# Second-layer and projection products as four strips of 32 stationary columns, the projection moved up in its step

## The edit

`outputs` and `project` hand each 128-column stationary tile to the array as four matmuls of 32 stationary columns, each writing 32 partitions of the result; all four use the same moving operand. `project` is moved in its step from behind the gate and turn pieces to ahead of `outputs`. The first `hidden` of a step stays ahead of both.

```diff
+            def strips(out, kept, moved, start, stop):
+
+                for j in range(P // BLOCK):
+                    rows = slice(BLOCK * j, BLOCK * (j + 1))
+                    last = nc.tensor.matmul(out[rows], kept[:, rows], moved, start=start, stop=stop, skip_group_check=True)
+                return last
+
...
                 for t in range(TILES):
-                    last = nc.tensor.matmul(bank_h[:, t * P:(t + 1) * P], o_in[rows, t * P:(t + 1) * P], proj_t[rows, :],
-                                            start=True, stop=True)
+                    last = strips(bank_h[:, t * P:(t + 1) * P], o_in[rows, t * P:(t + 1) * P], proj_t[rows, :], True, True)
                 last.then_inc(proj_made, 1)
...
                 for t in (2 * side, 2 * side + 1):
-                    last = nc.tensor.matmul(made[:, t * P:(t + 1) * P], hid[:, m, t * P:(t + 1) * P], w_out[:, m, :],
-                                            start=(m == 0 and t == (2 * side if job.ends else 0)), stop=(m == HT - 1),
-                                            skip_group_check=True)
+                    last = strips(made[:, t * P:(t + 1) * P], hid[:, m, t * P:(t + 1) * P], w_out[:, m, :],
+                                  m == 0 and t == (2 * side if job.ends else 0), m == HT - 1)
...
                 for job, m in tiles[:at_once]:
                     hidden(job, m)
+                for job in JOBS:
+                    if not job.first and job.project == step:
+                        project(job)
                 for job in JOBS:
                     for i in range(2 * HT):
                         if job.outs[i] == step:
                             outputs(job, i)
...
                     if job.gate == step:
                         gate(job)
-                for job in JOBS:
-                    if not job.first and job.project == step:
-                        project(job)
```

## The program it belongs to

```python
def ffn(x):                                   # x: tokens x 128
    coef = top2_gates(sigmoid(x @ gate.T))    # 8 experts
    lat = x @ fc1_w.T
    routed = sum(coef[e] * (relu2(lat @ w1[e].T) @ w2[e].T) for e in experts) @ fc2_w.T
    shared = relu2(x @ up_w.T) @ down_w.T     # 512 hidden columns
    return routed + shared

def attn(x):                                  # 16 heads of 8
    q, k, v = heads(x @ qkv_w.T); q, k = rope(q), rope(k)
    w = softmax(q @ k.T * SCALE + alibi)      # every query sees every key
    return (w @ v) @ proj_w.T + proj_b

x = x + 0.5 * ffn(layernorm(x))
x = x + attn(layernorm(x))
x = x + 0.5 * ffn(layernorm(x))
```

## Baseline

| what | before |
|---|---|
| device time, median of 3 | 751.51 us (750.61 to 752.77) |
| span of the profiled execution | 751.8 us |
| instructions | 14135 |
| TensorE matmul busy, records | 702.1 us (93%), 5396 |
| TensorE weight loads busy | 378.7 us (50%) |
| ScalarE busy | 541.7 us (72%) |
| VectorE busy | 439.2 us (58%) |
| chain that ended last, on TensorE / ScalarE / VectorE | 71% / 16% / 5% |
| chain, weighted sums `f_acc` L1064 | 19% |
| chain, exponentials L1437 | 14% |
| chain, second layer `f_bank_o` L1202 | 14% |
| chain, scores L1043 | 13% |

### Profiler output for the unedited kernel

How to read it: one execution, slowest core, us unless ns; L and a number is a source line. 1 busy time by engine, 2 the same in 40 slices (tenths; PEclk the granted TensorE clock), 3 DMA queues, 4 the chain that set the end, 5 groups by cost and what they waited for, 6 DMA issues and landing times.

```text
span 751.8 us, 14135 instructions
## 1 busy us (share of the span) xinstructions
PE 702.1 (93%) x5396; PEld 378.7 (50%) x5396; DVE 439.2 (58%) x1164; ACT 541.7 (72%) x469; POOL 203.1 (27%) x174
## 2 busy tenths in 40 slices
PE   4997999999999999999999999999998999998986
PEld 3885554355445544455545445454453444542575
DVE  4568354855865857568477483465455444435544
ACT  3676477867777778778786787777877878778514
POOL 1114312433332332332323323223122222221310
PEclk8798599999999999999999999999999999999999
DMA  8013402121064331115123102042322000010100
GB/s 261 1 29 112 147 25 74 48 89 37 9 197 95 89 90 33 49 44 130 27 61 89 51 19 86 19 98 48 104 48 63 3 4 20 13 47 20 37 16 19
DMA packets 41005, 46.07 MB, mean 61 GB/s; under 512 B 9186, under 2 KB 27210, under 8 KB 40802
## 3 DMA queue, kind: packets, MB, share of 16 engines
q1 hardware_dynamic: 39058, 43.70, 21.1%
q10 hardware_dynamic: 1872, 1.39, 0.6%
HBM read 25.48 MB, written 19.32 MB: 60 GB/s over the span
## 4 chain that ended last, share of the span: by engine, by line
PE 71%; ACT 16%; DVE 5%; issue 4%; POOL 1%; POOLq 0%; DVEq 0%; ACTq 0%
PE f_acc L1064 19%; ACT weights L1437 14%; PE f_bank_o L1202 14%; PE f_scores L1043 13%; PE f_bank_h L1014 12%; PE f_bank_h L1096 2%; PE f_bank_c L1180 2%; PE f_acc L1202 1%; PE f_scores L1014 1%; PE f_bank_h L1237 1%; DVE f_xn L1539 1%; PE f_bank_c L1144 1%; PE f_bank_c L1155 1%; PE f_bank_c L1146 1%; PE f_bank_h L1103 1%
## 5 line engine op out<-in xcount | busy, mean ns | idle before, releaser
L1437 ACT ACTIVATE weights<-f_scores 128x2048 f32<-128x2048 f32 (+6 forms) x220 | 400.1, 1819 | 115.5 <-PE f_scores L1043 112.7
L1064 PE MATMUL f_acc<-weights,v_res 128*9 128x512 f32 (+7 forms) x1920 | 233.7, 564 | 0.2
L1202 PEld LDWEIGHTS f_bank_o<-w_out,f_hid 128*128 128x128 f32 x928 | 120.6, 192 | 74.4 <-issue 63.9
L1202 PE MATMUL f_bank_o<-w_out,f_hid 128*128 128x128 f32 x928 | 137.5, 286 | 2.1 <-ACT f_hid L1356 0.9
L1043 PE MATMUL f_scores<-q_op,k_full 25*128 25x512 f32 (+10 forms) x1344 | 117.2, 391 | 18.4 <-ACT weights L1437 13.8
L1838 DVE TENSOR_TENSOR weights<-weights,ediag 128x512 f32<-128x512 f32 x128 | 91.2, 714 | 58.8 <-ACT weights L1437 57.8
L1476 POOL TENSOR_TENSOR f_hid<-f_hid,f_relu 128x512 f32<-128x512 f32 x52 | 75.0, 1443 | 144.7 <-DVE f_hid L1703 143.8
L1043 PEld LDWEIGHTS f_scores<-q_op,k_full 25*128 25x128 f32 (+1 forms) x1344 | 57.1, 185 | 82.5 <-ACT weights L1437 54.1
L1476 POOL TENSOR_TENSOR f_hid<-f_relu 128x512 f32<-128x512 f32 x52 | 58.5, 1127 | 130.9 <-ACT f_relu L1350 130.9
L1014 PE MATMUL f_bank_h<-xn_t,w_hi 128*128 128x512 f32 x224 | 83.9, 456 | 0.7 <-ACT f_relu L1350 0.7
L1703 DVE TENSOR_TENSOR f_hid<-f_relu,f_bank_c 128x512 f32<-128x512 f32 x54 | 37.0, 685 | 66.1 <-PE f_bank_c L1180 35.6
(11 more groups left out here) (245 smaller groups left out, 751.2 us busy)
## 6 DMA issues: line engine op xcount, KB each, us to landing
q_parts<-f_parts SPq DMA_DIRECT2D x24, 256.0 KB, 3.1
k_parts<-f_parts SPq DMA_DIRECT2D x24, 256.0 KB, 3.6
q_op<-q_parts SPq DMA_DIRECT2D x48, 96.0 KB
k_full<-k_parts SPq DMA_DIRECT2D x48, 96.0 KB
o_scratch<-f_o_out SPq DMA_DIRECT2D x124, 18.0 KB
x_ln<-in_L_attn_x_dram SPq DMA_DIRECT2D x8, 256.0 KB, 3.1
rope<-const_rope SPq DMA_DIRECT2D x1, 2048.0 KB, 11.0
x_scratch<-f_res SPq DMA_DIRECT2D x8, 256.0 KB, 2.4
```

Source lines behind the costliest of these rows:

```text
L1064: last = nc.tensor.matmul(acc[BLOCK * j:BLOCK * j + VW, 0:cols], v_res[:, c // HALVES, kt, col:col + VW], weights[:, n % WEIGHTS, j, at:at ...
L1202: last = nc.tensor.matmul(made[:, t * P:(t + 1) * P], hid[:, m, t * P:(t + 1) * P], w_out[:, m, :], start=(m == 0 and t == (2 * side if jo ...
L1437: nc.scalar.activation(weights[:, n % WEIGHTS, :, cols], scores[:, :, cols], ACT.Exp).then_inc(exps_done, 1)
```

## On the chip

Change in run time: +1.2%.

The changed kernel takes 760.69 us (median of 4 runs, 760.58 to 764.38) against 752.14 us for the kernel before in the same comparison: ratio 1.0125, 95% interval 1.0089 to 1.016. It is slower by 1.25%.

The account below looks back on a forecast made before the run. Each attention step was taken as bounded by the longer of ScalarE and TensorE. Change-overs saved (8 us), further calls (2) and projections (1), less 6 us of extra change-overs, gave about -5 us: 747 us, range 734 to 766.

Parts of the forecast that it names:

- Pace of the strips: Second-layer calls in strips, judged from the four-strip weighted sums: about 0.42 us a call against 0.44, almost nothing gained.
- The slower way that it named: If load-and-matmul pairs limit pace, 34 ns each: call 0.54 us for 0.44, 208 calls, kernel near 767 us; slower chance 0.33.
- the 2 us that it gave to further calls: Second-layer calls after the first in a step: each gives back about 0.02 us, 2 us in all.
- Calls right behind the weighted sums: About 80 attention steps lose a change-over of up to 0.2 us, about half kept near ScalarE's limit: 8 us gained.
- 1 us from the projections: The eight projections, cut into strips as well: 1 us gained.
- Steps with a first-layer product between: About 47 attention steps with a full-width first-layer product before the call: extra change-over of some 0.12 us, +6 us.

## Review

### Why the prediction was wrong

The prediction was 747 us, faster; the kernel takes 760.69 us, ratio 1.0125 (1.0089 to 1.016).

**Main cause.** The strips run at their forecast pace, but TensorE loses about 0.13 us when it goes from a 128-column product to strips (a call, half of the second-layer product of one row tile, went from 0.44 to 0.57 us behind a first-layer product) and 0.20 us when it goes from strips back to a 128-column product (the product that spreads the gate coefficients went from 0.24 to 0.43 us behind a call). Where strips stand between such products the change adds both: in the attention steps with a first-layer product ahead of the call, and in head and tail. With strips only in those places the kernel took 765.48 us, ratio 1.020 (1.0152 to 1.0247). With strips only where the call follows the weighted sums directly, it took 747.16 us, ratio 0.9953 (0.9926 to 0.9979). So the same edit helps in one kind of place and costs more in the other.

**Pace of the strips: right.** The prediction put a call (two tiles, 16 load-and-matmul pairs) at 0.42 us in strips against 0.44. Two calls take 0.87 us and three 1.31, so a further one takes 0.44. The slower way that it named, a pace of 34 ns a pair, was an estimate that no row gave; it did not come, as 0.44 / 16 is some 27 ns. But the 2 us that it gave to further calls did not come either: a further call took 0.44 us before as well.

**Calls right behind the weighted sums: the step that failed.** The prediction let some 80 steps lose a change-over of up to 0.2 us, keep half of it where ScalarE is the limit, and so gain 8 us, with 2 us more from later calls and 1 us from the projections. It counted only the change-over ahead of the call. In 46 of the 86 such steps a 128-column product follows the call, and there the change-over only moved: two calls went from 1.09 to 0.87 us and the spread product behind them from 0.24 to 0.43. Those 46 steps gained 0.7 us in all. The other 40 gained 2.95 us, not half each: 14 of them got 0.12 to 0.35 us shorter, while 19 are 2.48 to 2.51 us long before and after, about the exponential's 1.88 us and the 0.61 us that ScalarE then waits for the next scores, and kept nothing. One lost 0.63 us, as its second call waited for GpSimd's hidden tile. Together the 86 steps gained 3.6 us where 11 were forecast.

**Steps with a first-layer product between: mechanism right, half of it.** The prediction charged 0.12 us in some 47 steps, 6 us. The call went from 0.44 to 0.57 us, as charged. In 13 of the 44 steps counted a further 128-column product follows and pays as well, for example 0.44 + 0.24 to 0.57 + 0.43. The 31 steps without one lost 3.74 us (22 of them 0.09 to 0.14 each, four with the turn of the gate coefficients behind the call 0.21 to 0.23, five next to nothing), the 13 with one 4.11 (0.30 to 0.35 in 12 of them): 7.85 us.

**Head and tail: left out, at a cost of some 4 us.** The prediction had no term for them. Before the first scores and after the last exponential there are no weighted sums to follow, and the calls stand beside first-layer products; in the tail a first-layer product behind two calls takes 0.90 us for 0.70. Of the 8.55 us by which the measured times differ (760.69 less 752.14) the steps with second layer or projection explain 7.85 - 3.6 = 4.3, so some 4 us are left over (2 to 8 by the interval of the ratio). The traces point to head and tail for them. From the end of the first head job's residual sum to that of the second the three profiled kernels with strips in the head took 18.03 to 18.05 us, the three without 16.23 to 16.25, all six at full granted clock: +1.8 us. Up to the first of these sums the three with strips are 1.4 to 3.8 us later than the three without; between 28 and 44 us they also had 3.4 us at half clock that the others had not, so that part is not the strips' alone. The profiled executions themselves show only +0.53 us up to the fifth attention step, as TensorE's granted clock in the kernel before was at half (1.2 of 2.4 GHz) for 17.1 us between 74.8 and 95.3 us, and in the changed kernel for 6.8 us in the same part of the work. Just ahead of the longer of these stretches, from 71.4 to 74.8 us, the matmuls of the kernel before were busy for 2.1 us, at full clock. The tail grew by 1.57 us against a kernel before that had 3.4 us of it at half clock, from 726.8 us on; the kernel with strips beside 128-column products only had 3.4 us at half clock at the same place, and its tail grew by 3.10 us.

The sum of the profiled execution: -3.6 + 7.85 + 0.67 (steps without second layer or projection) + 0.53 + 1.57 = +7.0 us, which is 758.8 - 751.8. The parts for head, tail and the 93 steps without second layer or projection hold differences of the granted clock.

The rule for the change-overs stands in the Trainium skill, "TensorEngine Tiling (Array Packing)", Tiling Modes, Key Properties: "Mode switching requires drain". By that rule each change between strips and the full array costs; the trace agrees, with 0.24 us before and 0.43 after for the product that spreads the gate coefficients. The same section says that different tiles can load weights and multiply in parallel; for the multiplying the trace agrees, as 3712 strip matmuls of 276 ns in the mean keep TensorE busy for 131.4 us, and the 928 of 128 columns, of 286 ns, took 137.5 us.

**Moving the first-layer product behind the strips is no cure in this table of steps.** It takes the change-overs away (the call 0.44, the spread 0.23), but the order alone, without strips, cost: 757.29 us, ratio 1.0077 (1.0045 to 1.011), mainly since the first-layer product had been filling the wait of the second-layer call for its hidden tile. With strips in that order the kernel took 760.35 us.

**The 93 steps without second layer or projection.** They differ by +0.67 us in the changed kernel and by -0.55 to +0.82 in the others. The large jumps go with the granted clock: the changed kernel lost 1.26 us in a step at 290 us, where its clock was at half from 290.2 to 293.6 us, and the kernel before lost 1.05 us in a step at 583 us, where its own was at half from 583.4 to 586.8. Without the steps within 1 us of such a stretch the changed kernel differs by +0.16 us and the others by -0.56 to +0.26; the sums of the other kinds of steps change by no more than 0.02 us. What stays open is how much of the head's longer time belongs to the strips and how much to the clock, and why some of these 93 steps still differ.

### What to carry to other kernels

When a product is cut into strips, write down its neighbours on both sides: a change-over is saved only if the array is in strips ahead of it and is not needed 128 wide right behind it, otherwise it is moved or added. Do this for the head and the tail of the launch too, and look at the granted clock of both executions before a difference there is put down to the change. Cut by place, not by kind of product: the same helper with a condition on the step turned a loss of 1.25% into a gain of 0.5%. And before work is reordered to save a change-over, look what wait it was filling.

### What the runs showed of the hardware that was not expected

The number of held columns alone does not tell whether a product counts as a neighbour of strips or as a 128-column one. The product of the norms (L1250, 16 columns held, bf16) goes with the strips. Chain of the kernel before, behind second-layer calls:

```profile
415.32 1.09 PE f_bank_o L1202 x8
416.40 0.31 PE f_bank_h L1250
```

and of the kernel after:

```profile
418.74 0.87 PE f_bank_o L1015 x32
419.61 0.20 PE f_bank_h L1255
```

Here both products got shorter, by 0.22 and 0.11 us. The gain per place is largest there: the eight steps of this kind that have no first-layer product gained 1.24 of the 2.95 us above.

The turn of the gate coefficients (L1155, 16 columns held too, but a float32 transpose) goes with the 128-column products. Chain of the kernel before:

```profile
610.19 0.45 PE f_bank_o L1202 x4
610.64 0.44 PE f_bank_c L1155 x4
```

and of the kernel after:

```profile
614.31 0.57 PE f_bank_o L1015 x16
614.88 0.54 PE f_bank_c L1161 x4
```

Behind strips it takes 0.10 us more. No run here separates the type of the data from the transpose as the reason.
